# Row maxima of the first attention groups, spread over five projection chunks

**Trace summary.** How to read it: one execution, slowest core, us unless ns; L and a number is a source line. 1 busy time by engine, 2 the same in 40 slices (tenths; PEclk the granted TensorE clock), 3 DMA queues, 4 the chain that set the end, 5 groups by cost and what they waited for, 6 DMA issues and landing times.

```text
span 1240.3 us, 30191 instructions
## 1 busy us (share of the span) xinstructions
PE 1189.3 (96%) x10707; PEld 552.3 (45%) x10707; DVE 1005.2 (81%) x1221; ACT 843.2 (68%) x1062; POOL 603.0 (49%) x935
## 2 busy tenths in 40 slices
PE   5999999999999799999999999999999999999997
PEld 3566565565555233334334433343334433443333
DVE  6666666666678789998999999999999999999943
ACT  4544554554553377778778887888788878887884
POOL 5756656656653122343445444543454345434554
PEclk9999999999999699999999999999999999999998
DMA  9755455455483311331324313333143133331222
GB/s 268 175 164 168 146 161 163 144 167 161 144 190 125 78 44 45 103 89 50 96 75 108 95 45 105 78 95 95 47 123 109 44 95 87 95 95 45 70 70 86
DMA packets 157879, 134.70 MB, mean 109 GB/s; under 512 B 49472, under 2 KB 142144, under 8 KB 157760
## 3 DMA queue, kind: packets, MB, share of 16 engines
q1 hardware_dynamic: 157760, 133.08, 37.9%
HBM read 72.61 MB, written 50.33 MB: 99 GB/s over the span
## 4 chain that ended last, share of the span: by engine, by line
PE 53%; issue 8%; ACT 2%; DMA 2%; DVE 1%; SPq 1%; POOL 0%; ACTq 0%; DVEq 0%; POOLq 0%
PE ps L1325 20%; PE ps L1308 12%; PE ps L765 10%; PE ps L1361 4%; PE ps L773 3%; PE ps L1345 2%; DMA qs<-mp 2%; ACT pr L1237 2%; PE ps L1353 2%; SPq L978 1%; DVE mxp L789 1%; PE ps L1332 1%; ACT ot L1244 0%; POOL mp L1037 0%; DVE yt L1173 0%
## 5 line engine op out<-in xcount | busy, mean ns | idle before, releaser
L789 DVE TENSOR_REDUCE mxp<-ps 128x2 f32<-128x1024 f32 (+2 forms) x576 | 683.4, 1222 | 61.9 <-PE ps L765 33.5
L1237 ACT ACTIVATE pr<-ps 128x1024 f32<-128x1024 f32 x576 | 569.8, 1032 | 170.0 <-PE ps L1308 163.0
L1325 PE MATMUL ps<-pr,vt 128*32 128x512 f32 (+3 forms) x3072 | 314.7, 497 | 1.3 <-ACT ot L1244 0.7
L1047 POOL TENSOR_SCALAR_AFFINE_SELECT pr<-pr 128x256 f32<-128x256 f32 (+1 forms) x448 | 192.9, 451 | 122.8 <-ACT pr L1237 120.3
L1308 PE MATMUL ps<-qs,ks 50*128 50x512 f16 (+3 forms) x1536 | 226.0, 329 | 13.6 <-ACT pr L1237 3.8
L765 PE MATMUL ps<-ks,qs 48*128 48x512 f16 (+2 forms) x1792 | 226.6, 306 | 10.2 <-DVE mxp L789 4.9
L1037 POOL TENSOR_SCALAR mp<-mneg 32x128 f16<-32x128 f32 x32 | 9.2, 289 | 319.0 <-issue 304.9
L1308 PEld LDWEIGHTS ps<-qs,ks 50*128 50x128 f16 x1536 | 64.5, 93 | 212.4 <-issue 204.8
L653 PE MATMUL ps<-xTh,wguT 128*128 128x512 f16 x384 | 145.7, 379 | 0.8 <-ACT vs L543 0.8
L653 PE MATMUL ps<-xTl,wguT 128*128 128x512 f16 x384 | 145.5, 379 | 0.0
L765 PEld LDWEIGHTS ps<-ks,qs 48*128 48x128 f16 x1792 | 81.9, 94 | 138.1 <-issue 119.9
(11 more groups left out here) (101 smaller groups left out, 1294.8 us busy)
## 6 DMA issues: line engine op xcount, KB each, us to landing
v_d<-vs SPq DMA_DIRECT2D x16, 1024.0 KB, 5.2
vt<-v_d SPq DMA_DIRECT2D x32, 512.0 KB, 4.0
xs<-in_L_attn_x SPq DMA_DIRECT2D x16, 512.0 KB, 4.2
q_parts_d<-parts SPq DMA_DIRECT2D x16, 512.0 KB, 3.0
k_parts_d<-parts SPq DMA_DIRECT2D x16, 512.0 KB, 3.1
gate_d<-gs SPq DMA_DIRECT2D x16, 512.0 KB, 3.2
qs<-q_parts_d SPq DMA_DIRECT2D x64, 128.0 KB, 3.1
ks<-k_parts_d SPq DMA_DIRECT2D x64, 128.0 KB, 3.1
```

What stands on the lines that cost most here:

```text
L789: dve.tensor_reduce(dst, ps[:, slot:slot + 2, :].rearrange("p t (n s) -> p (t n) s", s=w), axis=AX.X, op=ALU.max).then_inc(keep["max_dve"] ...
L1047: pool.affine_select(out=blk, in_=blk, compare_op=ALU.is_ge, fill=0.0, base=0, pattern=[[0, 2], [0, len(hs)], [1, P]], channel_multiplier= ...
L1237: act.activation(probs(step, s).rearrange("p (t j) s -> p t j s", t=2)[:, :, hs[0]:hs[-1] + 1, 0:w], ps[:, slot:slot + 2, 0:w * len(hs)].r ...
L1325: ins = pe.matmul(ps[VW * j:VW * (j + 1), O0, lo - c * CH:CH], vt[g % 2][:, kb, j, :], probs(step, s)[:, j, at:at + w], start=first, stop= ...
```

**Starting point.**

| what | value |
|---|---|
| median of three runs | 1243.72 us |
| the profiled execution: its time, its span | 1242.05 us, 1240.3 us |
| PE (TensorE) busy | 1189.3 us, 96% |
| DVE (VectorE) busy | 1005.2 us, 81% |
| ACT (ScalarE) busy | 843.2 us, 68% |
| POOL (GpSimd) busy | 603.0 us, 49% |
| mean granted clock | 0.988 |
| maxima reductions on DVE (L789) | 576, mean 1222 ns |

**Reference program.**

```python
xn = _layernorm(x)                       # x: 8 x 1024 x 256
Q, K, V = (einsum('bsd,ed->bse', xn, w) for w in (wq, wk, wv))   # 16 heads of 16
Q, K = _apply_rope(Q, sin, cos), _apply_rope(K, sin, cos)
probs = softmax(where(causal, Q @ K.T / 4, -inf))
s = einsum('bsd,ed->bse', probs @ V, wo)
h = silu(xn @ wg.T) * (xn @ wu.T)        # 768 wide, int weights / 127
g = _silu(h @ wd.T)
out = x + s * g
```

**Patch.** The 25 units are placed in the last five projection chunks: four each in (5,1), (6,0) and (6,1), six in (7,0), seven in (7,1). Three batches are written out instead of one, and the loop is shorter by two. The query and key stacks of the first three groups are loaded one at a chunk from (5,0) on. In the last chunk the first group's maxima are transposed, negated, split and loaded, and ScalarE loads its Exp table at the end of the projection block. `first_maxima` is gone from the attention phase; `join_max`, `transpose_max`, `negate_max`, `split_max` and `load_max` are the same operations, moved out to be called from both phases.

```diff
-                with eng.Fori(1, B - 1) as b:
+                with eng.Fori(1, B - WRITTEN_OUT) as b:
                     for c in range(HALVES):
                         chunk((b, c), True)
-                for c in range(HALVES):
-                    chunk((B - 1, c), c + 1 < HALVES)
+                for b in range(B - WRITTEN_OUT, B):
+                    for c in range(HALVES):
+                        chunk((b, c), (b, c) != (B - 1, HALVES - 1))
...
-                        for g in range(NG - 1):
+                        if g < NG - 1:
                             load_stacks(sp, keep, (q_parts_d, k_parts_d), (0, g))
...
+                    if joined(step):
+                        load_max(sp, keep, (0, 0))
...
-                    peek(step, "q0")
+                    if joined(step):
+                        negate_max(dve, ps, keep, (0, 0), T0)
                     peek(step, "q1")
...
                 over_batches(act, chunk)
+                act.wait_ge(s_c, 10)
+                act.activation(exp_table[:, :], exp_table[:, :], ACT.Exp).then_inc(s_held, 1)
...
-PEEKS = ({"ffn1": 0, "ffn2": 1, "ffn3": 2, "ffn4": 3, "down0": 4, "down2": 5, "down4": 6},
-         {"q0": 7, "q1": 8, "k0": 9, "ffn1": 10, "ffn2": 11, "ffn3": 12, "ffn4": 13, "down0": 14, "down2": 15, "down4": 16})
+WRITTEN_OUT = 3
+FFN_PLACES = "ffn1", "ffn2", "ffn3", "ffn4"
+PLACES = (((3, 1), FFN_PLACES), ((2, 0), FFN_PLACES), ((2, 1), FFN_PLACES), ((1, 0), FFN_PLACES + ("down0", "down2")),
+          ((1, 1), ("q1", "k0") + FFN_PLACES + ("down0",)))
+PEEKED = [((0, 0), u) for u in range(18)] + [((0, 1), u) for u in range(SHIFT)]
...
-                for n, (ms, u) in enumerate(first_maxima):
-                    if n == 0:
-                        pe.wait_ge(max_dve.sem, max_dve.after((0, 0), PEEKED))
-                    if n >= SLOTS:
-                        pe.wait_ge(max_dve.sem, max_dve.after(first_maxima[n - SLOTS][0], first_maxima[n - SLOTS][1] + 1))
-                    queries_by_keys(pe, ps, keep, s_held, ms, u, slot_of(n - len(first_maxima)))
-                    if (ms, u) == ((0, 0), NM - 1):
-                        transpose_max((0, 0))
```

More of the change, by code:

```diff
@@ L257, in nxt, with peeked, joined @@
                 return step[0], step[1] + 1
-            def is_last(b):
-                return isinstance(b, int) and b == B - 1
+            def peeked(step, place):
+                return PEEKS.get((B - step[0], step[1]), {}).get(place) if isinstance(step[0], int) else None
+            def joined(step):
+                return isinstance(step[0], int) and step == (B - 1, HALVES - 1)
             def is_first(step):
@@ L268, in over_batches @@
                     chunk((0, c), True)
-                with eng.Fori(1, B - 1) as b:
+                with eng.Fori(1, B - WRITTEN_OUT) as b:
                     for c in range(HALVES):
                         chunk((b, c), True)
-                for c in range(HALVES):
-                    chunk((B - 1, c), c + 1 < HALVES)
+                for b in range(B - WRITTEN_OUT, B):
+                    for c in range(HALVES):
+                        chunk((b, c), (b, c) != (B - 1, HALVES - 1))
             @block.sync
             def _(sp):
-                for s in (t_hi, t_lo, qk_st, v_st, g_st):
+                for s in (t_hi, t_lo, qk_st, v_st, g_st, keep["mx_ld"]):
                     s.start(sp)
@@ L305, in chunk @@
                     b, c = step
-                    if is_last(b) and c == 0:
-                        sp.wait_ge(qk_st.sem, qk_st.after((0, HALVES - 1)))
-                        sp.wait_ge(s_ones, NG)
-                        for g in range(NG - 1):
+                    if isinstance(b, int) and b >= B - WRITTEN_OUT:
+                        g = (b - (B - WRITTEN_OUT)) * HALVES + c
+                        if g == 0:
+                            sp.wait_ge(qk_st.sem, qk_st.after((0, HALVES - 1)))
+                            sp.wait_ge(s_ones, NG)
+                        if g < NG - 1:
                             load_stacks(sp, keep, (q_parts_d, k_parts_d), (0, g))
-                    if not is_last(b):
+                    if not isinstance(b, int) or b < B - 1:
                         sp.wait_ge(ln_xn.sem, ln_xn.after(step))
@@ L357, in _ @@
                     s.start(dve)
-                for s in (keep["max_dve"], keep["mx_join"]):
+                for s in (keep["max_dve"], keep["mx_join"], keep["mx_neg"]):
                     s.start(dve)
@@ L402, in peek @@
                 def peek(step, place):
-                    if is_last(step[0]) and place in PEEKS[step[1]]:
-                        maximum(dve, ps, keep, (0, 0), PEEKS[step[1]][place], T0)
+                    if peeked(step, place):
+                        ms, u = peeked(step, place)
+                        maximum(dve, ps, keep, ms, u, T0)
+                        if (ms, u) == ((0, 0), len(query_units()) - 1):
+                            join_max(dve, keep, ms)
                 def rotate(step, i, pe_stage):
@@ L451, in _ @@
             def _(pool):
-                for s in (ln_ve, ln_rs, x_lo, rot_add, part_lo[1], lo_pool):
+                for s in (ln_ve, ln_rs, x_lo, rot_add, part_lo[1], lo_pool, keep["mx_parts"]):
                     s.start(pool)
@@ L498, in chunk @@
                         low_tokens(pool, nxt(step))
+                    if joined(step):
+                        split_max(pool, keep, s_held, (0, 0))
                     rotated(step, 0)
@@ L588, in _ @@
                 over_batches(act, chunk)
+                act.wait_ge(s_c, 10)
+                act.activation(exp_table[:, :], exp_table[:, :], ACT.Exp).then_inc(s_held, 1)
             @block.tensor
             def _(pe):
-                for s in (q_pe, k_pe, v_pe, gu_pe, down_pe, keep["max_pe"]):
+                for s in (q_pe, k_pe, v_pe, gu_pe, down_pe, keep["max_pe"], keep["mx_t"]):
                     s.start(pe)
@@ L607, in peek @@
                 def peek(step, place):
[L608 to L611, removed]
+                    if joined(step) and place == "q0":
+                        transpose_max(pe, ps, keep, (0, 0), T0)
+                    if peeked(step, place):
+                        ms, u = peeked(step, place)
+                        if ms == (0, 1) and u == 0:
+                            pe.wait_ge(keep["mx_neg"].sem, keep["mx_neg"].after((0, 0)))
+                        elif u:
+                            pe.wait_ge(keep["max_dve"].sem, keep["max_dve"].after(ms, u))
                         else:
                             pe.wait_ge(s_c, 9)
-                        queries_by_keys(pe, ps, keep, s_held, (0, 0), u, T0)
+                        queries_by_keys(pe, ps, keep, s_held, ms, u, T0)
                 def chunk(step, more):
@@ L687, in _ @@
                 over_batches(pe, chunk)
-PEEKS = ({"ffn1": 0, "ffn2": 1, "ffn3": 2, "ffn4": 3, "down0": 4, "down2": 5, "down4": 6},
-         {"q0": 7, "q1": 8, "k0": 9, "ffn1": 10, "ffn2": 11, "ffn3": 12, "ffn4": 13, "down0": 14, "down2": 15, "down4": 16})
-PEEKED = sum(len(p) for p in PEEKS)
+WRITTEN_OUT = 3
+SHIFT = 7
+FFN_PLACES = "ffn1", "ffn2", "ffn3", "ffn4"
+PLACES = (((3, 1), FFN_PLACES), ((2, 0), FFN_PLACES), ((2, 1), FFN_PLACES), ((1, 0), FFN_PLACES + ("down0", "down2")),
+          ((1, 1), ("q1", "k0") + FFN_PLACES + ("down0",)))
+PEEKED = [((0, 0), u) for u in range(18)] + [((0, 1), u) for u in range(SHIFT)]
+PEEKS = {}
+for chunk, places in PLACES:
+    PEEKS[chunk] = {place: PEEKED[sum(len(p) for p in PEEKS.values()) + n] for n, place in enumerate(places)}
+assert sum(len(p) for p in PEEKS.values()) == len(PEEKED)
 def key_steps():
@@ L790, in maximum, with join_max, transpose_max, negate_max @@
                       axis=AX.X, op=ALU.max).then_inc(keep["max_dve"].sem, 1)
+def join_max(dve, keep, step):
+    par = step[1] % 2
+    dve.wait_ge(keep["mx_t"].sem, keep["mx_t"].after(earlier(step, 2)))
+    dve.wait_ge(keep["max_dve"].sem, keep["max_dve"].after(step))
+    dve.tensor_reduce(keep["mxa"][par][:, :], keep["mxp"][par].rearrange("p h q s -> p (h q) s"), axis=AX.X,
+                      op=ALU.max).then_inc(keep["mx_join"].sem, 1)
+def transpose_max(pe, ps, keep, step, bank):
+    pe.wait_ge(keep["mx_join"].sem, keep["mx_join"].after(step))
+    pe.matmul(ps[0:GH * QB, bank, 0:P], keep["mxa"][step[1] % 2][:, :], keep["ident"][:, :],
+              start=True, stop=True).then_inc(keep["mx_t"].sem, 1)
+def negate_max(dve, ps, keep, step, bank):
+    dve.wait_ge(keep["mx_parts"].sem, keep["mx_parts"].after(earlier(step, 1)))
+    dve.wait_ge(keep["mx_t"].sem, keep["mx_t"].after(step))
+    dve.tensor_scalar(keep["mneg"][:, :], ps[0:GH * QB, bank, 0:P], -1.0 / MAX_UNIT, None, ALU.mult).then_inc(keep["mx_neg"].sem, 1)
+def split_max(pool, keep, held, step):
+    mneg, mp, mx_parts = keep["mneg"], keep["mp"], keep["mx_parts"]
+    pool.wait_ge(keep["mx_ld"].sem, keep["mx_ld"].after(earlier(step, 1)))
```

(53 more changed lines are left out.)

**Outcome.** New time over old: 0.9933, so faster.

The kernel after took 1234.26 us (median of four, 1233.72 to 1235.78), the kernel before 1243.67 us (median of four in the same comparison): ratio 0.9933, 95% interval 0.992 to 0.9945. By the medians it is 9.4 us faster; the ratio of 0.9933 stands for 8.3 us and its interval for 6.8 to 9.9 us, so steps of 2 to 4 us in what follows are not exact to the tenth.

The account below looks back on a forecast made before the run. TensorE was taken to bound projection, then VectorE's eight leftover reductions the stretch behind the barrier; 407.4 + 3.5 + 3.0 put the first score product at 413.9, not 420.5, 6.6 us less: 1237.0 us, range 1233.0 to 1241.0.

Parts of the forecast that it names:

- Where TensorE and VectorE stand: Projection and boundary: TensorE bounds projection; behind the barrier VectorE reduces eight leftover units, 7.55 of 8.80 us, with ScalarE idle.
- A price of 3.5 us in the projection phase: Projection chunks: eight units cost 4 us, the transpose 0.5, about 1 us of waits vanishes; projection ends 3.5 us later.
- waits on VectorE that would vanish from the crowded last chunks: Last projection chunk: part of the waits on VectorE should vanish, about 1 us.
- 3.0 us from the end of the last gate activation to the first product: Boundary: this distance stays 3.0 us, although the Exp table's load, 1.28 us, moves ahead of the barrier.
- the 6.6 us by which the first score product should have come earlier: Start of attention: first score product near 413.9 and not at 420.5, 6.6 us less.
- The clock unchanged and at the same cost: First part of group 0: the granted clock stays at 0.50 as before, at the same cost.
- The rival named in the prediction: After the barrier: low clock lasts a fixed time, giving some 5 us back, about 1242 us; no chance of its own.

**Why the time fell by 9.4 us, and where the prediction was right and wrong.**

The prediction was 1237.0 us (1233.0 to 1241.0), 6.6 us less than before; measured were 1234.26 us. The direction and the main mechanism were right; in the size, a price that was put too low is covered by two gains that were not seen or seen too small.

**The main cause.** Eight maxima units (each a score product on TensorE and a maximum reduction on VectorE) and the first attention group's transpose stood in single file between the barrier and the first exponential. Taking them across the barrier is the largest single step, 4.0 us of the 9.4. With the other 17 early units spread over five projection chunks, the stacks loaded early and the batches written out, but the eight still behind the barrier, the kernel took 1238.21 us (1237.30 to 1240.59), and with the eight moved as well 1234.26 (1233.72 to 1235.78). Between these two kernels the time from the start of the last gate activation to the first score product fell from 13.24 to 3.81 us, 9.4 us, and the five chunks grew from 126.18 to 131.82 us, 5.6 us; the difference is 3.8 us, and the traces' spans differ by 3.8 us. The move pays only where the units are spread: with all 25 ahead of the barrier in three chunks the boundary was just as short (3.81 us), and the kernel took 1243.14 us, no better than before, as VectorE was busy 25.55 us in the fullest chunk and TensorE waited 5.0 us on its reductions over the three.

**The ledger of the medians.** Writing two more batches out alone 2.4 us (1241.15; by its interval 1.2 to 3.5); loading the stacks one at a chunk on top, 0.1 us (1241.05); spreading the 17 units on top, 2.8 us (1238.21); the eight units, the transpose and the table across the barrier, 4.0 us (1234.26). The kernel before stood at 1243.5 to 1243.7 us in all comparisons, so these medians can be set side by side, but each step is uncertain by some 2 us, an estimate from the intervals. The Exp table's part of the last step is none that can be measured: put back behind the barrier it left 1234.75 us, at the same ratio to the kernel before.

**Where TensorE and VectorE stand.** The prediction said that the stretch behind the barrier is bound by VectorE's reductions, and that a unit behind a feed-forward block costs TensorE little. Right in its direction: the eight units and the transpose took 9.4 us at the boundary and 5.6 us in the chunks. Behind the barrier six of VectorE's reductions ran back to back for 6.88 us, and each of the last products waited for one.

**A price of 3.5 us in the projection phase.** The prediction put 0.5 us on each of the eight units and on the transpose, 4.5 us, and took 1 us back for waits on VectorE that would vanish from the crowded last chunks. This step failed in size: the five chunks grew by 5.3 us. The eight units and the transpose cost 5.6 us (126.18 to 131.82), and spreading the 17 gave back 0.5 us (126.67 to 126.18). A unit cost 0.50 to 0.54 us in the chunks with four, 0.62 in the one with six and more in the last, and TensorE's waits on the reductions were 1.4 us in the chunks of the kernel before and 1.3 in those of the kernel after, so nearly none of them vanished.

**3.0 us from the end of the last gate activation to the first product.** This held to 0.3 us: the activation ended at 412.53 and the first score product started at 415.25, 2.7 us on. The kernel after loads ScalarE's Exp table ahead of the barrier; with the load put back behind it the 2.7 us were 1.9, so the early load does delay the barrier; that hurt nothing, as the exponential needs the table either way. Of the 6.6 us by which the first score product should have come earlier, 5.3 came, at 415.25 and not at 413.9, and it is the price above that took the rest.

**The clock unchanged and at the same cost.** Nearly so. The stretch at the low level (1.2 of 2.4 GHz, granted clock 0.50) was 20.5 us long in the trace of before and 13.7 in that of after, and group 0 (from the first score product to the first output transpose) took 17.11 us instead of 16.28. The Trainium skill, "TensorE: Matmul & The Clock Gate", section "Terms", puts the penalty of low clock at its time times one half; by that, an estimate, 6.8 us less of it would give 3.4 us back. The trace does not agree here: group 0 got slower by 0.8 us, since 13.7 us of low clock now fall into it, where before 9.6 us did and the other 10.9 fell on the stretch ahead of it, in which TensorE's queue waited for VectorE. Over the traces the length of group 0 follows the low clock inside it: 16.28 and 16.26 us with 9.6 us of it, 17.11 and 17.21 with 13.7, 18.18 and 18.49 with 15.6 and 16.2, so a third of a microsecond or less for each. Of the two kernels with 10.2 us of it one fits (16.28, with the table put back) and one does not (16.81, with the extra products). The rival named in the prediction, a low clock that lasts ten microseconds more into full work and gives back 5 us, came in small: 4.1 us more, and 0.8 us given back.

**What was not seen.** Writing out two more batches was taken for free and neutral and gave 2.4 us, and spreading the units was put at 1 us and gave 2.8. Without them, the step that the prediction was about would have left about 1239.7 us (1243.67 less 4.0), so that the kernel ended below the forecast and not above it is luck. Where in the kernel these gains lie stays open. The chunks that hold the units account for 0.5 us of the spreading and none of the writing out, the stretch from gate to first score product for 0.8 of the spreading. The differences in group 0 (16.3 to 18.5 us in four kernels that do the same work in it) go with the low clock inside it; whether a placement favours the short stretches or chance did, one trace each can't say.

**What to carry to other kernels.**

Work that one engine must do in single file at a phase boundary cost its whole length there, and about 60% of it when it went behind another engine's long blocks: here 9.4 us at the boundary became 5.6 in five chunks. But count the reducing engine's time chunk by chunk: in chunks of 25.5 us with VectorE busy for 19.7 a unit cost 0.5 us, and where eleven units made it busy for 25.55 of 30.3 us the same move gained nothing. And measure the frame of a change (here the loop cut shorter) by itself before its gain is put down to the idea: here frame and spreading together gave more than the idea.

**What the runs showed of the hardware.**

- The low clock at the boundary is not avoided by a short idle time. With 3.7 us of idle TensorE it began 0.8 us after the first score product and lasted 13.7 us; with 2.8 us of idle (Exp table loaded behind the barrier) it began 0.4 us after and lasted 10.2; with 1.29 us (twelve extra products ahead of the barrier) it began some 4 us after, at about 420.7, and lasted 10.2, and neither of the two kernels with the shorter stretch was faster.
- The same program's executions are spread by up to 5.4 us (21 of the kernel before, 1240.05 to 1245.49), with mean granted clocks from 0.982 to 0.990 that do not sort the times: 1243.25 us at 0.982 and 1243.52 at 0.990. A difference of 3 us between two single traces is within that.
- Shortening the hardware loop by two batches and writing them out made the kernel 2.4 us faster, with the instruction queue moving slightly more (83 packets and 1.36 MB against 79 and 1.29). What makes it faster is not shown.
